# Cross-attention with 20 heads: short score matmuls placed between long projection matmuls, and a quarter of their exponents fed by VectorE

## The diff under test

The order of TensorE's instructions changes: `project`, `output`, `lse_scores` and `score` now issue single matmuls, and the first-scores matmuls of a block are issued one at a time with long matmuls between them. Blocks 2 and 3 go among second scores and the query projection, blocks 0 and 1 among the output projection. One block of four, block 1, is handled in another way: VectorE adds the negated maxima to its 480 text scores and writes them to a new buffer `shifted`, ScalarE takes one exponential over all of it, and VectorE sums it. The order of instructions on ScalarE and VectorE is adapted: among other things VectorE's five roundings of the next tile's x now stand together, after the read of block 3.

```diff
-            def lse_scores(t, g, rt):
+            def lse_score(t, g, rt, j):
...
-                wait(pe, summed_exp, RT * u + rt - 1)
-                for j in range(J):
-                    last = nc.tensor.matmul(l_bank[rt % 2][:, j * KEYS:(j + 1) * KEYS],
-                                            stack[0:SCORED, g, j, rt * P:(rt + 1) * P], kst[0:SCORED, j, g, :],
-                                            start=True, stop=True)
-                last.then_inc(lse_mm, 1)
+                        wait(pe, summed_exp, A_BLOCKS * u - 1)
+                    elif rt == 1:
+                        wait(pe, summed_exp, A_BLOCKS * u)
+                    elif rt == 2:
+                        pe.wait_ge(summed_exp, A_BLOCKS * u + 1)
+                    else:
+                        pe.wait_ge(lse_read, RT * u + 2)
+                mm = nc.tensor.matmul(l_bank[rt % 2][:, j * KEYS:(j + 1) * KEYS],
+                                      stack[0:SCORED, g, j, rt * P:(rt + 1) * P], kst[0:SCORED, j, g, :],
+                                      start=True, stop=True)
+                if j == J - 1:
+                    mm.then_inc(lse_mm, 1)
...
             def iteration(t, p):
...
-                    if runs(*s):
-                        score(*s, 0)
-                    for k in range(3):
-                        project(*now, k)
-                    if runs(*c):
-                        turn(*c)
-                    if runs(*b):
-                        lse_scores(*b, 3)
-                    if runs(*s):
-                        score(*s, 1)
-                    for k in range(3, G):
-                        project(*now, k)
-                    if runs(*s):
-                        values(*s)
-                    if runs(*a):
-                        lse_scores(*a, 0)
-                    if runs(*o):
-                        output(*o, half, range(3))
-                    if runs(*a):
-                        lse_scores(*a, 1)
-                    if runs(*o):
-                        output(*o, half, range(3, G))
-                    if runs(*a):
-                        lse_scores(*a, 2)
+                    for j in range(2):
+                        if runs(*s):
+                            score(*s, j)
+                        if runs(*b):
+                            lse_score(*b, 2, j)
+                    for i in range(7):
+                        project(*now, i)
+                        if i < 2 and runs(*b):
+                            lse_score(*b, 2, 2 + i)
+                    if runs(*s):
+                        for j in range(2, J):
+                            score(*s, j)
+                    if runs(*c):
+                        turn(*c)
+                    for i in range(7, THIRDS):
+                        project(*now, i)
+                        if i < 7 + J and runs(*b):
+                            lse_score(*b, 3, i - 7)
+                    if runs(*s):
+                        values(*s)
+                    for i in range(THIRDS):
+                        if runs(*o):
+                            output(*o, half, i)
+                        if runs(*a) and i < J:
+                            lse_score(*a, 0, i)
+                        if runs(*a) and 10 <= i < 10 + J:
+                            lse_score(*a, 1, i - 10)
...
+            def exps_shifted(t, g):
+                act.wait_ge(lse_read, RT * (G * t + g) + 2)
+                nc.scalar.activation(shifted[:, :, :], shifted[:, :, :], ACT.Exp).then_inc(shifted_exp, 1)
...
                     if runs(*b):
+                        exps_shifted(*b)
                         exps_and_sums(*b, 2, q)
...
-                    if runs(*a):
-                        exps_and_sums(*a, 1, 1 - q)
...
+                copied = nc.vector.tensor_scalar(ip_s[:, q, :, rt, :], scores[:, :, TEXT:], 1.0, None, ALU.mult)
+                if rt == 1:
+                    wait(dve, text_summed, u)
+                    dve.wait_ge(low_done, RT * u + rt + 1)
+                    copied = nc.vector.tensor_tensor(shifted[:, :, :], scores[:, :, 0:TEXT],
+                                                     low[:, q, 0, :, rt].unsqueeze(2).to_broadcast([P, J, TEXT]),
+                                                     ALU.add)
+                copied.then_inc(lse_read, 1)
+
+            def sum_text(t, g, q):
+                dve.wait_ge(shifted_exp, G * t + g + 1)
+                nc.vector.tensor_reduce(sums[:, q, 0, :, 1], shifted[:, :, :], AX_X, ALU.add).then_inc(text_summed, 1)
```

More of the change, by code:

```diff
@@ L340, in attention @@
     v_now = sb("v_now", [KEYS, D])
+    shifted = sb("shifted", [P, J, TEXT])
     ip_s = sb("ip_s", [P, 2, J, RT, IP])
@@ L379, in attention @@
     q_hi_done, exp_done, rows_copied = sem("q_hi_done"), sem("exp_done"), sem("rows_copied")
-    summed_exp, ip_exp_done = sem("summed_exp"), sem("ip_exp_done")
+    summed_exp, shifted_exp, ip_exp_done = sem("summed_exp"), sem("shifted_exp"), sem("ip_exp_done")
     log_done, att_hi_done = sem("log_done"), sem("att_hi_done")
     q_lo_done, low_done, lse_read = sem("q_lo_done"), sem("low_done"), sem("lse_read")
-    mant_done, expo_done, log_e_done = sem("mant_done"), sem("expo_done"), sem("log_e_done")
+    text_summed, mant_done, expo_done, log_e_done = sem("text_summed"), sem("mant_done"), sem("expo_done"), sem("log_e_done")
     part_done = sem("part_done")
@@ L393, in attention @@
     KST_DMAS, Q_DMAS = 3, 4
+    THIRDS, A_BLOCKS = 3 * G, RT - 1
     def earlier(t, g, lag):
@@ L519, in _, with project @@
         def _(pe):
-            def project(t, g, k):
-                if g == 0:
+            def project(t, g, i):
+                k, part = i // 3, i % 3
+                if g == 0 and part == 0:
                     pe.wait_ge(x_hi_done, G * t + k + 1)
                     pe.wait_ge(x_lo_done, G * t + k + 1)
-                if k == 0:
+                if i == 0:
                     before = g - 1 if isinstance(t, int) and t == 0 else g
@@ L529, in project @@
                 bank = project_bank(t, g)
[L530 to L537, removed]
@@ L539, in lse_scores @@
-            def lse_scores(t, g, rt):
-                u = G * t + g
-                if rt == 0:
-                    pe.wait_ge(q_stacked[g], Q_DMAS * 16 * (t + 1))
-                    pe.wait_ge(kst_loaded[g], KST_DMAS * 16 * batches(t))
-                wait(pe, summed_exp, RT * u + rt - 1)
-                for j in range(J):
-                    last = nc.tensor.matmul(l_bank[rt % 2][:, j * KEYS:(j + 1) * KEYS],
-                                            stack[0:SCORED, g, j, rt * P:(rt + 1) * P], kst[0:SCORED, j, g, :],
-                                            start=True, stop=True)
-                last.then_inc(lse_mm, 1)
@@ L552, in score @@
-            def score(t, g, pair):
-                if pair == 0:
-                    pe.wait_ge(m_stacked[g], 16 * (t + 1))
[L556 to L561, removed]
+                w = wq_lo if part == 1 else wq_hi
@@ new lines, in project @@
+                mm = nc.tensor.matmul(bank[:, :], w[:, k, cols], (x_lo if part == 0 else x_hi)[:, k, :],
+                                      start=i == 0, stop=i == THIRDS - 1)
+                if i == THIRDS - 1:
+                    mm.then_inc(q_mm, 1)
+                elif g == G - 1 and part == 2:
+                    mm.then_inc(x_used, 1)
+            def lse_score(t, g, rt, j):
+                u = G * t + g
+                if j == 0:
+                    if rt == 0:
+                        pe.wait_ge(q_stacked[g], Q_DMAS * 16 * (t + 1))
+                        pe.wait_ge(kst_loaded[g], KST_DMAS * 16 * batches(t))
+                        wait(pe, summed_exp, A_BLOCKS * u - 1)
[10 more added lines that the diff above has]
+                    mm.then_inc(lse_mm, 1)
@@ L563, in values, with score @@
+            def score(t, g, j):
+                pair, i = j // 2, j % 2
+                if j == 0:
+                    pe.wait_ge(m_stacked[g], 16 * (t + 1))
+                if i == 0:
+                    wait(pe, exp_done, 2 * (G * t + g) + pair)
+                mm = nc.tensor.matmul(s_bank[:, i, :], kst[:, j, g, :], stack[:, g, j, :], start=True, stop=True)
+                if i == 1:
+                    mm.then_inc(score_mm, 1)
             def values(t, g):
@@ L580, in turn, with output @@
                 nc.tensor.transpose(t_bank[:, 0:P], by_query[:, :], idn[:, :]).then_inc(turned, 1)
-            def output(t, m, p, ks, bank=o_bank, used=None):
-                free = m if used is None else used
+            def output(t, m, p, i, bank=o_bank, used=None):
+                k, part = i // 3, i % 3
                 cols = slice(m * P, (m + 1) * P)
[L586 to L597, removed]
+                if i == 0:
+                    wait(pe, out_done, G * t + (m if used is None else used))
+                if m == 0 and part == 0:
+                    pe.wait_ge(att_lo_done, G * t + k + 1)
```

(73 more changed lines are left out.)

## What the kernel has to compute

```python
q = _split_heads(hidden_states @ w_q, HEADS)            # 20 heads of 32
out_text = _sdpa(q, text @ w_k, text @ w_v)             # heads split, softmax over 120 keys
out_ip = _sdpa(q, ip_h @ w_k_ip, ip_h @ w_v_ip, mask=mask_ip)   # softmax over 8 keys
out = (out_text + out_ip) @ w_out + b_out + residual
```

## The kernel as it stood

| | before |
|---|---|
| median of three runs | 1035.36 us |
| profiled execution, its own time | 1035.36 us |
| its span | 1033.6 us |
| TensorE matmuls busy | 981.8 us (95%) |
| TensorE busy from 200 to 900 us | 698.66 of 700 us, granted clock 1.00 |
| ScalarE busy, whole span / 200 to 900 us | 754.0 us / 581.31 of 700 us |
| VectorE busy, whole span / 200 to 900 us | 519.5 us / 397.09 of 700 us |
| ScalarE, 4 exponents with sums of one block, one after another | 1.34 us (502.71 to 504.05) |
| VectorE, maxima of one block (L803) | 0.66 us each |
| ScalarE copies of 512 elements (L740) | 0.62 us each |

### Its profile

The page is one execution under the profiler, slowest core; times in us unless marked ns, Lnnn a source line. Parts: engine busy times, 40 slices in busy tenths (PEclk is TensorE's granted clock), DMA queues, the critical chain, the costliest instruction groups (busy, mean ns, idle before and its releaser), DMA issues.

```text
span 1033.6 us, 17494 instructions
## 1 busy us (share of the span) xinstructions
PE 981.8 (95%) x4995; PEld 724.9 (70%) x4995; DVE 519.5 (50%) x1390; ACT 754.0 (73%) x3149; POOL 253.3 (25%) x641
## 2 busy tenths in 40 slices
PE   8994688999999999999999999999999999999995
PEld 3563566677777777777777677777777777777663
DVE  0411354556464655556465556465655556464521
ACT  0222677788888888888888788888888888888841
POOL 0000141414132231414141424132231414141110
PEclk9998778899999999999999999999999999999998
DMA  8845956778879888788789888878799788777622
GB/s 327 298 177 115 140 86 103 126 142 148 159 144 177 173 152 162 142 159 146 154 151 174 165 145 148 157 147 153 150 169 184 147 161 150 151 131 126 118 75 91
DMA packets 97507, 158.28 MB, mean 153 GB/s; under 512 B 11495, under 2 KB 27236, under 8 KB 97156
## 3 DMA queue, kind: packets, MB, share of 16 engines
q1 hardware_dynamic: 97411, 157.17, 76.6%
HBM read 66.44 MB, written 25.07 MB: 89 GB/s over the span
## 4 chain that ended last, share of the span: by engine, by line
PE 85%; DMA 4%; ACT 1%; DVE 1%; SPq 1%; issue 0%; DVEq 0%
PE l_bank L547 14%; PE q_bank L530 9%; PE q_bank L531 9%; PE q_bank L532 9%; PE o_bank L592 9%; PE o_bank L594 8%; PE o_bank L593 8%; PE s_bank L559 8%; PE pv_bank L571 8%; DMA stack<-by_row 1%; DMA outT<-res 1%; ACT l_bank L719 1%; PE t_bank L580 1%; DMA stack<-q_lo 1%; DVE low L803 0%
## 5 line engine op out<-in xcount | busy, mean ns | idle before, releaser
L719 ACT ACTIVATE l_bank<-l_bank,low 128x120 f32<-128x120 f32 x1280 | 428.2, 336 | 105.3 <-DVE ip_s L807 105.3
L803 DVE TENSOR_REDUCE low<-l_bank 128x4 f32<-128x480 f32 x320 | 210.1, 657 | 331.8 <-PE l_bank L547 329.9
L719 ACT ACTIVATION_READ_ACCUMULATOR l_bank<-l_bank,low 128x1 f32 x1280 | 266.8, 208 | 0.0
L547 PEld LDWEIGHTS l_bank<-kst,stack 101*128 101x128 f32 x1280 | 182.8, 195 | 110.0 <-issue 65.2
L547 PE MATMUL l_bank<-kst,stack 101*128 101x128 f32 x1280 | 198.5, 280 | 22.4 <-ACT l_bank L719 14.7
L710 ACT ACTIVATE probs<-s_bank 128x1024 f32<-128x1024 f32 x160 | 164.3, 1027 | 67.2 <-PE s_bank L559 60.3
L530 PE MATMUL q_bank<-x_lo,wq_hi 128*128 128x512 f32 x390 | 160.6, 412 | 7.4 <-DMA kst<-coef_r 7.4
L531 PE MATMUL q_bank<-x_hi,wq_lo 128*128 128x512 f32 x390 | 159.4, 409 | 0.0
L532 PE MATMUL q_bank<-x_hi,wq_hi 128*128 128x512 f32 x390 | 158.6, 407 | 0.0
L592 PE MATMUL o_bank<-att_lo,wo_hi 128*128 128x512 f32 x370 | 153.5, 415 | 1.5 <-DVE res L847 1.5
L594 PE MATMUL o_bank<-att_hi,wo_hi 128*128 128x512 f32 x370 | 146.1, 395 | 0.0
(11 more groups left out here) (111 smaller groups left out, 990.9 us busy)
## 6 DMA issues: line engine op xcount, KB each, us to landing
stack<-q_hi SPq DMA_DIRECT2D x160, 256.0 KB
x_sb<-xT SPq DMA_DIRECT2D x80, 256.0 KB, 4.8
stack<-q_lo SPq DMA_DIRECT2D x80, 256.0 KB
res<-xT SPq DMA_DIRECT2D x80, 256.0 KB, 4.3
outT<-res SPq DMA_DIRECT2D x80, 256.0 KB, 3.9
stack<-mask_d SPq DMA_DIRECT2D x80, 40.0 KB
w_a<-wk SPq DMA_DIRECT2D x8, 320.0 KB, 5.9
w_c<-wv SPq DMA_DIRECT2D x1, 2560.0 KB, 13.3
```

Of the source, the lines that this page charges most:

```text
L547: last = nc.tensor.matmul(l_bank[rt % 2][:, j * KEYS:(j + 1) * KEYS], stack[0:SCORED, g, j, rt * P:(rt + 1) * P], kst[0:SCORED, j, g, :], ...
L719: last = nc.scalar.activation(text, text, ACT.Exp, bias=low[:, q, 0, j, rt:rt + 1], accum_out=sums[:, q, 0, j, rt:rt + 1])
L803: nc.vector.tensor_reduce(low[:, q, 0, :, rt], scores[:, :, 0:TEXT], AX_X, ALU.max, negate=True).then_inc(low_done, 1)
```

## Measured

The kernel now needs 4.3% more time.

The changed kernel takes 1081.18 us (median of four runs, 1076.94 to 1082.87), against 1035.4 us before: a ratio of 1.0431, 95% interval 1.039 to 1.0472. It became slower by about 46 us.

What follows compares the result with a forecast made beforehand. Between 200 and 900 us TensorE was taken as never idle, so what each matmul occupies, or new waits, sets the time. 1035.4 - 4 (ScalarE relief at the start) + 1 (new waits) gave 1032 us, range 1002 to 1043.

Steps and rivals of the forecast that it cites:

- VectorE has room: On VectorE, the moved block adds some 1.4 us a unit, estimated from two passes over 480 elements, which VectorE can take.
- 1 us for all new waits: In the forecast's sum, +1 us on TensorE; the roundings' waits were put at 1 to 2 us in all.
- The roundings at the turn of a tile: In a tile's last unit, five 0.66 us roundings before the next first block's read: TensorE waits 0.1 us in most tiles.
- strongest counter-case: The roundings, 3.3 us together, delay exponents that free a bank by a microsecond in each of 16 tiles: 1048 us.
- Short matmuls among long ones: On TensorE, a short first-scores matmul costs its own 0.11 us whatever its neighbours; sixteen a unit stay at 1.8 us.
- a load wholly hidden: On TensorE, a short matmul's load hides beside a long neighbour; at 0.07 us each the time falls to about 985 us.
- Alternating gains nothing: In the steady part, placing short matmuls between long ones on TensorE saves no time; each still costs 0.11 us.
- The relief of ScalarE: In the first units, where TensorE waits 14.7 us for ScalarE, moving one block's exponents with sums returns about 4 us.

## Review

### Why the prediction was wrong

**The main cause.** The change moved VectorE's finish of an output block (adding bias and residual) from the end of its step, the loop's pass over one unit, into the middle of the next one; the diff above leaves these lines out. The store of that block, which waits for the finish, is the first transfer that SyncE issues in a step, so it and everything behind it went out about 2.5 us later (3.08 us into the step, 0.58 before). In most steps there is room for that. At the three changes of batch four more loads stand in the queue, behind the store and ahead of the normalising rows (the logarithms of the sums, which the second scores need). In one such step the rows were issued 8.13 us into it, where a plain step lasts 11.05, TensorE could go on only 5.44 us after that, and its second scores waited. With the finish put back alone, 1081.2 us became 1048.6; with the four loads moved ahead of the store alone, 1051.0. So some 30 to 33 of the 46 us lost are this. Copying the rows earlier on ScalarE changed nothing (1081.3 us). The Trainium skill, "DMA: Bandwidth & Descriptors", section "Anatomy of one DMA — SWDGE (gpsimd) path", says of DMA engines that they do not wait on semaphores, and that such a wait is taken on the issuing sequencer before dispatch. That section describes transfers issued by GpSimd; these are issued by SyncE, and the trace agrees for them: from 320 to 390 us SyncE waited 31.0 us for the finish ahead of its stores, and 0.2 us ahead of the loads behind them.

**The step that failed: "VectorE has room", and 1 us for all new waits.** The prediction said that VectorE, with some 1.4 us more per unit, has room, and its sum put all new waits at 1 us. The size of the added work was right (the two new passes take 0.66 and 0.65 us), and VectorE is busy for 58% of the span. But room in busy time says nothing about when a result comes. The prediction did not follow the moved finish to the store and from there down SyncE's queue, where a late store makes late rows. The profile before had the warning. At a change of batch the rows went out at 337.96 us in a step that began at 332.65; with the 5.44 us of the changed kernel they would be usable at about 343.4, an estimate, and the next step's second scores began at 343.71. And TensorE's only wait between 200 and 900 us was for these rows, 1.3 us at the second change of batch.

**The roundings at the turn of a tile: right mechanism, wrong size.** The prediction said that the five roundings of x standing together would make TensorE wait 0.1 us in most tiles, 1 to 2 us in all. The turn of a tile took 11.94 us instead of 11.01, which is 0.92 in each of 14 tiles, or 13 us. With two of the five put back before the read of block 3 the turn took 11.18 us, 10.6 us less in 14 tiles, and the kernel 1067.1 us, 14.1 less. The term was mis-sized about ninefold. It counted only the bank that the exponents free, where some 0.5 us was lost, and left out the projection of the next tile, which lost another 0.4 while that tile's rounded parts were due. The prediction had named one microsecond per tile as its strongest counter-case, 1048 us in all, and for this term that was close; that the whole came out above even that is the main cause above, which it had not named.

**Short matmuls among long ones: right on occupation.** The prediction held that a first-scores matmul occupies TensorE for 0.11 us whatever its neighbours are. Alternating, the distance between two of them is 0.35 us with a long one of 0.23 between, and the plain step is 11.05 us against 11.01 before. The alternative, a load wholly hidden and about 985 us, is refuted. For comparison, the Trainium skill's "TensorE: Matmul & The Clock Gate", section "Back-to-back issue gap", gives about 81 ns a matmul for sustained pairs of load and matmul of 128 columns; the rows here show 0.11 us for this kernel's operands, and the measurement decides.

**What it missed in the same place.** "Alternating gains nothing" was taken to mean that it costs nothing. With the loads ahead of the store and two roundings put back, the kernel took 1037.0 us alternating and 1022.7 us with each block's four matmuls together: alternating costs 14.3 us. A block's last score comes about 0.7 us later, and at the start, where TensorE waits for the exponents of the block, the delay counts (waits for ScalarE's exponents 18.4 us alternating, 11.9 in blocks; first values of tile 1 at 197.72 and 187.92 us).

**The relief of ScalarE: hidden.** The prediction expected about 4 us back at the start, from taking one block's exponents with sums off ScalarE. The changed kernel's first values of tile 1 came 5.8 us later than before (200.34 against 194.56; 3.2 to 5.8 later in the six kernels that alternate). Without the alternation, with the loads ahead of the store and two roundings put back, they came 6.6 us earlier (187.92), and the whole ran at 0.9881 of the time before. So a relief of about the size expected is there once a block's matmuls stand together, and alternating hid it. Of the 13.5 us between the two profiled spans (1033.6 and 1020.1) another 4.6 lie after the first values of the last tile, where the prediction had counted nothing. Whether the moved block or other parts of the new order bring these gains was not separated.

**The clock as an addition.** After a standstill of 3.54 us TensorE worked at a granted clock of 0.50 (1.2 GHz) for several microseconds, so the stalls cost more than their waits: 30 us at the three changes of batch, with 20.6 us of waits from 200 to 900 us. The Trainium skill's "TensorE: Matmul & The Clock Gate", section "What's actually happening", calls the throttled state the default, which activity releases; the trace agrees, with the clock down after the standstill and back at 1.00 by 379 us.

### What to carry to other kernels

When an instruction is moved, follow what its result releases, through the queue of the engine that issues the transfers too: behind a store that waited, every later transfer of this queue waited, and the step with the most transfers shows it first. Judge a reordering at the rare steps (change of batch, turn of a tile, first units), not only in the plain step, which here changed by 0.04 us while the kernel lost 46. A block that another engine waits for should be finished early; here, spreading it among other work of the same engine delayed its last part by 0.7 us without making the work shorter.

### What the runs showed of the hardware that was not expected

A matmul of 128 columns in these 32-bit operands cost 0.11 us alone between long ones just as in a row of four, although a long one with four times the columns costs only 0.23. And the time that a transfer takes in SyncE's queue does not follow its bytes: the loads of 64 KB for keys and values took about 0.6 us each, as long as the rows' transfer of 32 KB, while a store of 256 KB took 0.34.
